# Two fp16 halves of the turned probabilities, or one fp32 copy, as the stationary operand of the product with V

**Profiler page.** One profiled execution on the slowest core, in us unless ns is written; L12 is line 12 of the kernel. 1 busy time (PEld: TensorE's weight loads), 2 busy tenths in 40 slices (PEclk: granted clock), 3 DMA queues, 4 the chain that ended last, 5 costly groups with the idle time before them and its releaser, 6 DMA issues.

```text
span 566.4 us, 13278 instructions; the slowest of 8 cores (557.0 to 566.4 us)
## 1 busy us (share of the span) xinstructions
PE 457.3 (81%) x4598; PEld 422.4 (75%) x4598; DVE 440.2 (78%) x1319; ACT 386.9 (68%) x888; POOL 199.2 (35%) x251
## 2 busy tenths in 40 slices
PE   3837878799789979979978778887789787988756
PEld 3737857689788978978878677776689686877746
DVE  2755999978889988988878999899876989587220
ACT  2344787778658768768668788688787877877312
POOL 2340242443344444424435323232434333312313
PEclk9965678979979979989989998899899989998959
DMA  7596832320230220220210413030402303000000
GB/s 191 126 185 153 144 97 65 86 67 20 57 94 20 57 75 2 58 74 2 66 49 2 105 32 100 16 104 24 113 20 65 87 25 89 2 21 1 19 1 19
DMA packets 56001, 35.88 MB, mean 63 GB/s; under 512 B 6016, under 2 KB 52096, under 8 KB 55936
## 3 DMA queue, kind: packets, MB, share of 16 engines
q1 hardware_dynamic: 51760, 27.44, 19.7%
q10 hardware_dynamic: 4176, 7.60, 5.7%
HBM read 13.53 MB, written 1.05 MB: 26 GB/s over the span
## 4 chain that ended last, share of the span: by engine, by line
PE 47%; DVE 27%; ACT 10%; issue 9%; DMA 4%; POOL 3%; POOLq 0%; DVEq 0%; ACTq 0%; SPq 0%; PEldq 0%
PE T L856 9%; PE PT L898 9%; PE T L858 8%; PE T L857 8%; DVE PL L679 6%; PE SC L887 4%; DVE xhat L706 4%; DVE PR L659 4%; PE AV L914 3%; PE T L938 3%; ACT hf L581 3%; DVE bn L690 3%; ACT PR L540 2%; DVE nmax L653 2%; PE T L836 2%
## 5 line engine op out<-in xcount | busy, mean ns | idle before, releaser
L527 ACT ACTIVATE PH<-PT 128x512 f16<-128x512 f32 (+1 forms) x208 | 117.1, 563 | 48.3 <-PE PT L898 47.1
L898 PE MATMUL PT<-ident,PR 128*128 128x128 f32 x768 | 131.6, 295 | 18.2 <-DVE PL L679 15.3
L679 DVE TENSOR_TENSOR PL<-PT,PH 128x512 f16<-128x512 f32 (+1 forms) x208 | 133.6, 642 | 14.6 <-ACT PH L527 14.5
L540 ACT ACTIVATE PR<-PR,nmax 128x256 f32<-128x256 f32 (+1 forms) x288 | 123.1, 479 | 6.6 <-DVE nmax L659 5.8
L898 PEld LDWEIGHTS PT<-ident,PR 128*128 128x128 f32 x768 | 96.3, 152 | 29.6 <-issue 25.8
L887 PE MATMUL SC<-KS,QS 96*128 96x256 bf16 (+1 forms) x416 | 82.4, 282 | 5.1 <-ACT PR L540 4.8
L856 PE MATMUL T<-XH,WH 128*128 128x256 f32 x232 | 77.1, 332 | 3.4 <-DVE XL L712 1.7
L914 PE MATMUL AV<-V,PH 128*128 128x49 bf16 x768 | 71.6, 191 | 7.3 <-DVE osum L672 7.1
L479 POOL TENSOR_TENSOR hl<-hf,hh 128x512 fp32r<-128x512 f32 x36 | 46.3, 1285 | 78.7 <-ACT hh L587 78.7
L857 PE MATMUL T<-XL,WH 128*128 128x256 f32 x232 | 70.3, 303 | 0.0
L914 PE MATMUL AV<-V,PL 128*128 128x49 bf16 x768 | 70.0, 188 | 0.0
(11 more groups left out here) (127 smaller groups left out, 1103.5 us busy)
## 6 DMA issues: line engine op xcount, KB each, us to landing
QS<-parts SPq DMA_DIRECT2D x156, 64.0 KB, 2.8
KS<-parts SPq DMA_DIRECT2D x156, 64.0 KB, 2.7
X<-weights ACTq DMA_DIRECT2D x18, 256.0 KB, 6.7
ctx_tok<-ctx_in SPq DMA_DIRECT2D x9, 256.0 KB, 3.1
hf<-weights ACTq DMA_DIRECT2D x6, 256.0 KB, 6.0
X<-x SPq DMA_DIRECT2D x5, 256.0 KB, 3.7
mask_add<-mask SPq DMA_DIRECT2D x5, 256.0 KB, 2.9
stage<-weights ACTq DMA_DIRECT2D x5, 256.0 KB, 6.3
```

What stands on the lines that cost most here:

```text
L527: act.activation(PH[j % RING_T][:, blocks(a), :], PT[j % 2][:, blocks(a), :], ACT.Copy).then_inc(sem("p_high"), 1)
L540: ins = act.activation(probs, scored, ACT.Exp, bias=nmax[:, j % RING_P, qt:qt + 1], scale=-1.0)
L679: dve.tensor_tensor(PL[j % RING_T][:, at, :], PT[j % 2][:, at, :], PH[j % RING_T][:, at, :], ALU.subtract).then_inc(sem("p_low"), 1)
L898: ins = pe.transpose(PT[j % 2][:, block_of(kc, qt), :], PR[:, j % RING_P, qt, kc * P:(kc + 1) * P], ident[:, :])
```

**Starting point.**

- time, median of 3 runs: 563.39 us (563.16 to 565.35)
- profiled execution, span of its slowest core: 566.4 us (cores 557.0 to 566.4)
- busy: TensorE matmul, its weight load: 457.3 us (81%), 422.4 us (75%)
- busy: VectorE: 440.2 us (78%)
- busy: ScalarE: 386.9 us (68%)
- busy: GpSimd: 199.2 us (35%)
- granted TensorE clock, mean of that core: 0.901

**Task.**

```python
def attend(x, kv, mask_add):                   # one of three; b, s, d = 32, 256, 256
    q, k, v = (heads(x @ Wq.T + bq), heads(kv @ Wk.T + bk), heads(kv @ Wv.T + bv))   # 16 heads of 16
    score = jnp.einsum('bshd,bthd->bhst', q, k) / scale + mask_add
    p = jax.nn.softmax(score, axis=-1)
    return jnp.einsum('bhst,bthd->bshd', p, v).reshape(b, s, d) @ Wo.T + bo

x = x + attend(norm(x), norm(x), mask) + ctx @ Wg.T + bg
x = x + relu(norm(x) @ W1.T + b1) @ W2.T + b2                   # FF = 1024
x = x + attend(norm(x), norm(x), block_sparse_and_causal)       # blocks kept by a router on element 0
x = x + attend(norm(x), ctx, none)
x = x + relu(norm(x) @ W3.T + b3) @ W4.T + b4
```

**Change tried.** The turned probabilities are copied once, as fp32 (PK in place of PH and PL), by VectorE for every fourth head and by ScalarE for the others. The product with V is an fp32 matmul with PK as the stationary operand and a V of 17 fp32 columns as the moving one: four matmuls a head (three in the second kind) in place of eight (six). V is copied once, and VectorE's and GpSimd's work on its parts falls away. VectorE divides straight from PSUM, where it summed the three parts before; GpSimd's multiplication falls away. `o_tok` gets a second buffer.

```diff
-VC = 3 * HD + 1
+VC = HD + 1
...
-EXP_LAG, TURN_LAG, SPLIT_LAG, AV_LAG, OUT_LAG = 1, 2, 3, 4, 5
+EXP_LAG, TURN_LAG, COPY_LAG, AV_LAG, OUT_LAG = 1, 2, 3, 4, 5
...
+COPY_BY_VECTOR = 4
...
-        V = [sb(f"V{n}", [P, TT, H, VC], BF16) for n in range(2)]
+        V = [sb(f"V{n}", [P, TT, H, VC]) for n in range(2)]
...
-        PH = [sb(f"PH{n}", [P, KC * TT, P], FP16) for n in range(RING_T)]
-        PL = [sb(f"PL{n}", [P, KC * TT, P], FP16) for n in range(RING_T)]
-        osum = sb("osum", [P, TT * GROUP, HD])
+        PK = [sb(f"PK{n}", [P, KC * TT, P]) for n in range(RING_T)]
...
-        AV = ps("AV", [P, TT * GROUP, VC])
+        AV = ps("AV", [P, TT, GROUP, VC])
...
+        def by_vector(j):
+            return j % COPY_BY_VECTOR == COPY_BY_VECTOR - 1
+
+        def copied(j):
+
+            own = sum(by_vector(i) == by_vector(j) for i in range(j + 1))
+            return sem("copied_by_vector" if by_vector(j) else "copied_by_scalar"), own
...
@@ gpsimd
-                elif name == "v":
...
-                    pool.tensor_copy(v[:, :, :, HD:2 * HD], by_head).then_inc(sem("v_mid"), 1)
...
-            def outputs(j):
...
-            stream([(outputs, OUT_LAG)], [], piece)
+            stream([], [], piece)
...
@@ scalar
-            def high(j):
-
+            def copy_turned(j):
+
+                if by_vector(j):
+                    return
                 a = attention(j)[0]
                 act.wait_ge(sem("turned"), j + 1)
                 if j >= RING_T:
                     act.wait_ge(sem("av_done"), j - RING_T + 1)
-                act.activation(PH[j % RING_T][:, blocks(a), :], PT[j % 2][:, blocks(a), :],
-                               ACT.Copy).then_inc(sem("p_high"), 1)
+                act.activation(PK[j % RING_T][:, blocks(a), :], PT[j % 2][:, blocks(a), :],
+                               ACT.Copy).then_inc(copied(j)[0], 1)
...
@@ vector
-            def sums(j):
+            def outputs(j):
 
                 if j % GROUP == GROUP - 1:
+                    g, q = j // H, j % H // GROUP
                     dve.wait_ge(sem("av_done"), j + 1)
...
-                    dve.reciprocal(orec[:, :], AV[:, :, 3 * HD])
-                    dve.tensor_reduce(osum[:, :, :], AV[:, :, 0:3 * HD].rearrange("p g (r f) -> p g f r", r=3),
-                                      axis=AX.X, op=ALU.add).then_inc(sem("o_sum"), 1)
-
-            def low_half(j):
+                    rec = orec[:, :].rearrange("p (t h) -> p t h", h=GROUP)
+                    dve.reciprocal(rec, AV[:, :, :, HD]).then_inc(sem("reciprocal_done"), 1)
...
+                    dve.wait_ge(sem("reciprocal_done"), j // GROUP + 1)
+                    dve.tensor_tensor(
+                        o_tok[g % 2][:, :, q * GROUP * HD:(q + 1) * GROUP * HD].rearrange("p t (h f) -> p t h f", f=HD),
+                        AV[:, :, :, 0:HD], rec.unsqueeze(3).to_broadcast([P, TT, GROUP, HD]),
+                        ALU.mult).then_inc(sem("o_ready"), 1)
+
+            def copy_turned(j):
+                if not by_vector(j):
+                    return
                 a = attention(j)[0]
-                dve.wait_ge(sem("p_high"), j + 1)
-                at = blocks(a)
-                dve.tensor_tensor(PL[j % RING_T][:, at, :], PT[j % 2][:, at, :], PH[j % RING_T][:, at, :],
-                                  ALU.subtract).then_inc(sem("p_low"), 1)
+                dve.wait_ge(sem("turned"), j + 1)
+                if j >= RING_T:
+                    dve.wait_ge(sem("av_done"), j - RING_T + 1)
+                dve.tensor_copy(PK[j % RING_T][:, blocks(a), :], PT[j % 2][:, blocks(a), :]).then_inc(copied(j)[0], 1)
...
@@ tensor
                 if j >= 2:
-                    pe.wait_ge(sem("p_low"), j - 1)
+                    pe.wait_ge(*copied(j - 2))
...
                 if j % GROUP == 0 and j:
-                    pe.wait_ge(sem("o_sum"), j // GROUP)
-                pe.wait_ge(sem("p_low"), j + 1)
+                    pe.wait_ge(sem("o_ready"), j // GROUP)
+                pe.wait_ge(*copied(j))
                 for qt in range(TT):
                     nk = 1 if a == 1 and qt == 0 else KC
                     for kc in range(nk):
-                        for half in (PH, PL):
-                            ins = pe.matmul(AV[:, qt * GROUP + h % GROUP, :], half[j % RING_T][:, block_of(kc, qt), :],
-                                            V[g % 2][:, kc, h, :], start=(kc == 0 and half is PH),
-                                            stop=(kc == nk - 1 and half is PL))
+                        ins = pe.matmul(AV[:, qt, h % GROUP, :], PK[j % RING_T][:, block_of(a, kc, qt), :],
+                                        V[g % 2][:, kc, h, :], start=(kc == 0), stop=(kc == nk - 1))
                 ins.then_inc(sem("av_done"), 1)
```

More of the change, by code:

```diff
@@ L193 @@
 HIDDEN = order(lambda n: n.startswith("up"))
-BUILT = order(lambda n: n in ("qk0", "v", "qk1"))
+BUILT = order(lambda n: n in ("qk0", "qk1"))
 CONTEXTS = order(lambda n: n == "trc")
@@ L231, in program @@
         rest = [sb(f"rest{n}", [P, TT, D]) for n in range(2)]
-        V = [sb(f"V{n}", [P, TT, H, VC], BF16) for n in range(2)]
+        V = [sb(f"V{n}", [P, TT, H, VC]) for n in range(2)]
         PR = sb("PR", [P, RING_P, TT, S])
         nmax = sb("nmax", [P, RING_P, TT])
-        PH = [sb(f"PH{n}", [P, KC * TT, P], FP16) for n in range(RING_T)]
-        PL = [sb(f"PL{n}", [P, KC * TT, P], FP16) for n in range(RING_T)]
-        osum = sb("osum", [P, TT * GROUP, HD])
+        PK = [sb(f"PK{n}", [P, KC * TT, P]) for n in range(RING_T)]
         orec = sb("orec", [P, TT * GROUP])
-        o_tok = sb("o_tok", [P, TT, D])
+        o_tok = [sb(f"o_tok{n}", [P, TT, D]) for n in range(2)]
         hf = sb("hf", [P, KC, S])
@@ L263, in program @@
         stage = [hf, X[4], X[3], X[2], sb("stage0", [P, KC, S])]
-        bv_spread = o_tok
+        bv_spread = o_tok[0]
         bg_row = rest[1][:, 1, :]
@@ L279, in w_in, with block_of @@
             return W[:, at:at + n]
-        def block_of(kc, qt):
-            return qt if kc == 0 else KC * TT - 1 - qt
+        def block_of(a, kc, qt):
+            return TT * kc + qt - (a == 1 and kc == 1)
         def blocks(a):
             return slice(0, KC * TT - (a == 1))
+        def by_vector(j):
[3 more added lines that the diff above has]
+            return sem("copied_by_vector" if by_vector(j) else "copied_by_scalar"), own
         def side(stage_name):
@@ L425, in _ @@
             for n in range(2):
-                pool.memset(V[n][:, :, :, 3 * HD:VC], 1.0).then_inc(sem("ones_set"), 1)
+                pool.memset(V[n][:, :, :, HD:VC], 1.0).then_inc(sem("ones_set"), 1)
             pool.wait_ge(sem("pool_zeroed"), 3)
@@ L466, in piece @@
                                        ALU.subtract).then_inc(sem("qk_low"), 1)
-                elif name == "v":
[L468 to L471, removed]
-                    pool.tensor_copy(v[:, :, :, HD:2 * HD], by_head).then_inc(sem("v_mid"), 1)
-                    pool.wait_ge(sem("v_mid"), g + 1)
-                    pool.tensor_tensor(v[:, :, :, 2 * HD:3 * HD], by_head, v[:, :, :, HD:2 * HD],
-                                       ALU.subtract).then_inc(sem("v_low"), 1)
                 elif name in ("up0", "up1", "up2", "up3"):
@@ L571, in piece @@
                                    bank(name, k)[:, :, :].rearrange("p t (h f) -> p t h f", f=HD),
-                                   ACT.Copy).then_inc(sem("v_high"), 1)
+                                   ACT.Copy).then_inc(sem("bank2_freed"), 1)
                 elif name in ("up0", "up1", "up2", "up3"):
@@ L594, in _ @@
                 load_unit(n)
-            stream([(high, SPLIT_LAG), (exps, EXP_LAG)], [], piece)
+            stream([(copy_turned, COPY_LAG), (exps, EXP_LAG)], [], piece)
         @block.vector
@@ L670, in sums @@
                         dve.wait_ge(sem("o_ready"), j // GROUP)
-                    dve.reciprocal(orec[:, :], AV[:, :, 3 * HD])
-                    dve.tensor_reduce(osum[:, :, :], AV[:, :, 0:3 * HD].rearrange("p g (r f) -> p g f r", r=3),
-                                      axis=AX.X, op=ALU.add).then_inc(sem("o_sum"), 1)
-            def low_half(j):
+                    rec = orec[:, :].rearrange("p (t h) -> p t h", h=GROUP)
+                    dve.reciprocal(rec, AV[:, :, :, HD]).then_inc(sem("reciprocal_done"), 1)
+                    if q == 0 and g >= 2:
+                        pa, pb = ATTENTIONS[g - 2]
+                        dve.wait_ge(*product("tro", ("ffn0", "mid", "ffn1")[pa], pb))
+                    dve.wait_ge(sem("reciprocal_done"), j // GROUP + 1)
[6 more added lines that the diff above has]
+                    return
                 a = attention(j)[0]
-                dve.wait_ge(sem("p_high"), j + 1)
-                at = blocks(a)
-                dve.tensor_tensor(PL[j % RING_T][:, at, :], PT[j % 2][:, at, :], PH[j % RING_T][:, at, :],
```

(31 more changed lines are left out.)

**After the run.** Change in run time: +19.8%.

The changed kernel takes 679.84 us (671.13 to 682.27, 6 runs) where the kernel before takes 564.57 us: 1.198 times as long, 95% interval 1.190 to 1.205, some 115 us more. Two of the six runs, at 681.21 and 682.27 us, had one die lagging behind the other; the ratio and its interval leave them out, and the other four lie at 671.13 to 679.92 us. The profiled execution has a span of 669.3 us on its slowest core, and the cores lie close together, at 659.2 to 669.3 us. The mean granted clock of its cores is 0.829 to 0.847, against 0.901 to 0.915 in the profiled execution before.

A forecast was written before the change was run, and what follows sets the result against it. No engine is full in the pipeline of heads; TensorE (47% of the span) and VectorE (27%) take turns ending the slots. 563 - 41 (VectorE) - 4 (ScalarE) - 3 (GpSimd) + 27 (TensorE's products) = 542 us, range 522 to 567 us.

The forecast's parts named there:

- The price of the product: TensorE's product with V: 1536 x 0.024 = 37 us become 768 x 0.125 = 96 us, 2.6 times as much.
- How much of it reaches the end: TensorE's products with V on the chain of waits: 3%, 17 us, forecast to grow by 27 us.
- Columns and the load: Narrow fp32 products on TensorE: seventeen columns cost little more than one, as loading the stationary block seems to set the price.
- The relief of the other engines: Less work in the pipeline of heads takes off the chain: VectorE 41 us, ScalarE about 4, GpSimd perhaps 3.
- The other side: TensorE already paces nearly all slots: 59 us land whole, relief returns 34; 588 us at worst, some 575; slower 0.19.

**Why the prediction was wrong.**

**Main cause.** The product with V became far dearer on TensorE, and TensorE then ended nearly everything. In the trace a plain fp32 matmul is two records, called passes here, each with an fp32 load of the 128x128 stationary block, and a pass takes 0.10 us at full clock where one with fp16 halves takes 0.024 us. The change writes half as many matmuls, but the trace has as many passes as before, 1536, at more than four times the price: 154 us at full clock in place of 37. With that product alone put into the kernel before, and all its other work kept, the time rose from 564.71 to 702.46 us, by 138 us. In the changed kernel, products of one long pass (type fp32r) took the time from 679.84 to 580.92 us, and products of one 16-bit pass, which leave out the low halves, to 539.18 us. Part of the loss lies with TensorE's clock, which fell along with it: some 40 us, by the estimate below.

**The price of the product: the step that failed.** The prediction put 0.12 to 0.135 us on a fp32 *matmul*, from a run of eight one-column products within 1.08 us at the start of the kernel before. That gave 96 us for 768 products, of which it let 27 us reach the end. The time was nearly right for one record, which took 0.10 us; the count was wrong. The eight records were four written matmuls. This could be seen in the trace of before, in the instructions of that line (count: shortest/median/longest ns, first and last start, forms):

```profile
L836 PE MATMUL T<-smalls,X x72: 168/352/373, 12.4 to 76.6; 128*128 128x1 f32 x72
...
L836 PE MATMUL T<-smalls,hf x24: 212/352/373, 8.1 to 72.8; 128*128 128x1 f32 x24
...
L836 PE MATMUL T<-smalls,stage x24: 171/250/352, 20.1 to 55.9; 128*128 128x1 f32 x24
```

These are 120 records, while the loop writes four matmuls for each of 15 weight units, 60 in all. The fp32 transposes, 768 written and 768 records, do not show the doubling, so a fp32 type in the row is not enough to tell; the count against the source is. At 1536 x 0.10 = 154 us at full clock and up to 0.19 us each at half, the product is 174 us of the chain of waits that ended last, not the 17 + 27 = 44 us of the forecast.

The Trainium skill, "FP8 and Floating Point Precision", section "TensorE Precision Notes", states four passes through the array for true fp32. The trace shows two records for each matmul. A 256-column fp32 product of the kernel before, beside a 256-column one of fp32r, which is one record a matmul, shows that each fp32 record takes about twice the time (TensorE's timeline):

```profile
22.13 0.28 PE L856 MATMUL T<-WH,XH 128*128 128x256 f32 x1
22.25 0.28 PE L857 MATMUL T<-WL,XH 128*128 128x256 f32 x1
...
23.19 1.10 PE L841 MATMUL T<-hf,o_tok 128*128 128x256 f32 x4 [0.19 <-DVE o_tok L628]
```

The fp32r records (the first two) start 0.12 us apart. Four fp32 records, two written matmuls, fill 1.10 us with the 0.38 us of the last, so they start about 0.24 us apart. So the page's four passes fit the wide product, as two records of double length. At 17 columns the records are not longer: 0.10 us each, where one-record fp32r products of 18 columns came 0.11 us apart, so there the four do not show.

**How much of it reaches the end: the step behind it, which failed too.** The prediction let the products' 17 us of the chain grow in proportion to their price. With the right price that gives 17 x 154 / 37 = 71 us, 54 us more, and the sum 563 - 48 + 54 = 569 us, far from 679.84. What landed was no proportion but the whole and more: 117 us of added passes at full clock, and 138 us measured with the product alone. A part of the chain counts only what ended something before; with TensorE at 84% of the span in place of 47%, most of the products do.

**Columns and the load.** The prediction held that seventeen columns would cost little more than one. That was right: in the kernel before, eight records of one column filled 0.94 us up to the next instruction, 0.12 us each, and with 17 columns a record took 0.10 us. The load is the same, 192 ns (median) at full clock. The Trainium skill, "TensorE: Matmul & The Clock Gate", section "Weight-path perf modes — Fast Weight Load (FWL) and DoubleRow", says that the fast load of a full block is left out for fp32. The rows agree: a weight load of fp16 halves took 96 ns, one of the fp32 copy 192 ns (medians).

**The relief of the other engines.** The prediction credited 48 us (41 for VectorE, 4 for ScalarE, 3 for GpSimd) by shrinking VectorE's 153 us of the chain in proportion to its busy time. The busy time fell much as said, by 96 of 440 us where 120 were put down. But when the changed kernel had 16-bit products, each done twice so that TensorE had 1536 short passes as before, the time fell by 18 us only, to 547.15 us. VectorE's part of the chain did shrink there, from 153 to 60 us, more than forecast. A share of the chain is no credit: where VectorE no longer ended a stretch, TensorE (266 to 311 us of the chain) and the DMA (23 to 38 us) did. The two parts nearly add up: +138 for the product and -18 for the relief make +120 us, and the change measured +115 us.

**The clock.** The forecast took it as it was. After the change the granted clock stood at 0.50, the 1.2 GHz level, for 60 us on end in the middle of the run, with TensorE busy for 59.99 of them. In those 60 us it ran 310 records, 5.2 per us; in a stretch at 1.00 it ran 186 in 20 us, 9.3 per us. As an estimate from these rows, with a somewhat different mix of instructions, that stretch costs 60 - 310 / 9.3 = 27 us. What the fall costs over the whole run can be read from the changed kernel's own cores, which run the same instructions at different clocks. In the four runs at 671.13 to 679.92 us one core took 640.6 us at a clock of 0.877 and one 678.0 us at 0.814, and a line through all 32 such pairs gives 5.8 us for each 0.01 of clock. As an estimate from that line, the core profiled after, 669.3 us at 0.829, would take some 628 us at the 0.901 of the core before. So of the 103 us between the two profiled executions about 62 would remain at one clock, and about 41 lie with its fall. No run set the clock, so that share is not shown beyond this estimate. What is shown is that the 60 us stretch went when the second pass went: with one long pass a product the clock of the slowest core, over stretches of 50 us, stayed between 0.83 and 0.97 from 150 us on.

**The other side.** The prediction named the right way to a slower kernel, TensorE setting the pace of nearly all of the pipeline's slots, but priced it at 575 to 588 us, with 59 us at most for the product. Its mechanism was right and its size came from the miscounted price: with 154 - 37 = 117 us in place of the 59, its worst case is 563 + 117 - 34 = 646 us. What is left to 679.84 us, 34 us, is about what the clock's fall is put at above.

**What to carry to other kernels.**

Before a 16-bit split is traded for "one fp32 matmul", count the records of a fp32 matmul against those written in the source: here it is two, each with a weight load that isn't the fast one, so eight fp16 matmuls of 49 columns cost TensorE a quarter of four fp32 ones of 17 (0.19 and 0.81 us). With so narrow a moving operand the stationary block's type and the number of passes set the price here, not the columns: 0.024 us with 49 columns and 0.025 with 17 for fp16, 0.12 us with one and 0.10 with 17 for fp32. And a share of the chain on an engine says where the end lies today; take its engine's relief as worth a good deal less than that share until the next engine in line has been priced, and work added to an engine as landing whole, not by its old share: here 117 us of added passes made 138 us, the clock's fall included.

**What the runs showed of the hardware that was not expected.**

TensorE's granted clock can stand at 1.2 GHz for 50 and 60 us while the engine is busy all the time: 250 and 310 records in stretches with 50.00 of 50 and 59.99 of 60 us busy at 0.50. Shortly before it fell the second time, at about 365 us, the engine had stood idle for 1.01 us, waiting for the division of the group before; it rose again at about 436 us, shortly after a piece of 256-column weight products, with no pause. A full busy row was no sign of a full clock here.
